# Edge matrix on GpSimd in four pieces, layer-0 score rows read from their PSUM bank, fewer fillers, new turns

## The diff under test

The step `edges` leaves VectorE's list; GpSimd gets `edges0` to `edges3`, one block of 128 rows each. The layer-0 score row is no longer copied: VectorE reads it from PSUM bank 1, and TensorE turns unit 1 into that bank only after the four logit steps. The fillers behind turned rows go (4 and 3 products at two norms of each graph). All four tables of turns are new.

```diff
-KEEP_WARM = {"heads": 2, "norm1": 8, "turned1": 4, "norm2": 6, "turned2": 3}
+KEEP_WARM = {"heads": 2, "norm1": 8, "norm2": 6}
...
-    + norm(2, ["stats2_3"]) + ["edges", "half2", "rows2", "kinds", "h0", ...
+    + norm(2, ["stats2_3"]) + ["half2", "rows2", "kinds", "h0", ...
 SCALAR_STEPS = (
-    rows(0) + ["dst0", "values0", "u0", ...
+    rows(0) + ["values0", "u0", ...
-GPSIMD_STEPS = ["var0", "var1", "var2", "relu2", "var3", "g0_old", "g1_old", "g2_old"]
+GPSIMD_STEPS = ["var0", "var1", "edges0", "edges1", "edges2", "edges3", "var2", "relu2", "var3", "g0_old", "g1_old", "g2_old"]
...
     "gpsimd": (
-        1, 1, 1, 1, 2, 2, 2, 2, 1, 1, 1, 1,
+        1, 1, 1, 1, 1, 1, 2, 2, 3, 3, 2, 2, 1, 1, 1, 1,
     ),
...
+        def spread_row(p, head):
+            return p.spread[:, head - 1, :] if head else p.banks[1][:, :]
...
+                elif step[:5] == "edges":
+                    c = int(step[5])
+                    pool.wait_ge(p.mask0_ready, C)
+                    pool.wait_ge(p.mask1_ready, 1)
+                    pool.wait_ge(p.count_ready, 1)
+                    g.tensor_scalar(p.edges[:, c, :], p.adj_i[:, c, :], 0.0, 0.0, ALU.is_equal, ALU.is_equal).then_inc(p.edges_ready, 1)
...
             def spread_of(p, head):
                 act.wait_ge(p.dst_ready, head + 1)
-                if head == 1:
-                    act.wait_ge(p.logits_ready, C)
-                s.activation(p.spread[:, max(head - 1, 0), :], p.banks[head % 2 if head else 1][:, :],
-                             ACT.Copy).then_inc(p.dst_copied, 1)
+                s.activation(p.spread[:, head - 1, :], p.banks[head % 2][:, :], ACT.Copy).then_inc(p.dst_copied, 1)
...
             def masked_max(p, unit, head, c):
-                last = v.tensor_tensor_reduce(out=..., in0=p.spread[:, max(head - 1, 0), :],
+                last = v.tensor_tensor_reduce(out=..., in0=spread_row(p, head),
...
-                v.scalar_tensor_tensor(row, p.spread[:, max(head - 1, 0), :], p.s1_lift[:, head, c:c + 1], row, ALU.min,
+                v.scalar_tensor_tensor(row, spread_row(p, head), p.s1_lift[:, head, c:c + 1], row, ALU.min,
...
-                elif step == "edges":
-                    dve.wait_ge(p.mask0_ready, C)
-                    dve.wait_ge(p.mask1_ready, 1)
-                    dve.wait_ge(p.count_ready, 1)
-                    v.tensor_scalar(p.edges[:, :, :], p.adj_i[:, :, :], 0.0, None, ALU.not_equal).then_inc(p.edges_ready, 1)
...
             def turn_rows(p, n):
-                if n in NORMS_ON_SCALAR:
-                    keep_warm(f"turned{n}", p.banks[3])
...
             def turn_probs(p, unit):
                 if unit == C:
-                    pe.wait_ge(p.dst_copied, HEADS)
+                    pe.wait_ge(p.dst_copied, H1)
                 elif unit >= 2:
                     pe.wait_ge(p.pT_copied, unit - 1)
+                elif unit == 1:
+                    pe.wait_ge(p.logits_ready, C)
...
                 elif part == "agg":
                     if r == 0:
-                        pe.wait_ge(p.edges_ready, 1)
+                        pe.wait_ge(p.edges_ready, C)
```

More of the change, by code:

```diff
@@ L59 @@
     + ["stats2_1", "rden1_2", "scaled2", "joined2", "stats2_2", "rden1_3", "scaled3", "joined3"]
-    + norm(2, ["stats2_3"]) + ["edges", "half2", "rows2", "kinds", "h0", "h1", "w0", "h2", "w1", "h3", "w2", "w3", "x3"] + norm(3, ["stats3"])
+    + norm(2, ["stats2_3"]) + ["half2", "rows2", "kinds", "h0", "h1", "w0", "h2", "w1", "h3", "w2", "w3", "x3"] + norm(3, ["stats3"])
     + rounds(("split",), "agg", "joint_r", "joint_n", "joint_z", "mix", "state", "turn"))
 SCALAR_STEPS = (
-    rows(0) + ["dst0", "values0", "u0", "u1", "t0", "u2", "t1", "u3", "t2", "t3"] + rows(1) + ["count", "dst1", "dst2", "dst3", "dst4"]
+    rows(0) + ["values0", "u0", "u1", "t0", "u2", "t1", "u3", "t2", "t3"] + rows(1) + ["count", "dst1", "dst2", "dst3", "dst4"]
     + [s for n in UNITS1 for s in [f"v{n}"] + [f"q{n - 1}"] * (n > 0) + [f"a{n // 4 - 1}"] * (n > 1 and n % 4 == 1)] + ["q15", "a3"]
@@ L78 @@
     "vector": (
[4 rows of a table removed]
[4 rows of a table added]
     ),
     "scalar": (
[3 rows of a table removed]
[3 rows of a table added]
     ),
     "tensor": (
-        3, 1, 1, 2, 1, 1, 7, 6, 1, 2, 5, 4, 1, 1, 1, 1, 10, 1, 3, 1, 1, 1, 2, 1, 1, 2, 1, 2, 2, 2,
-        1, 2, 1, 8, 1, 2, 1, 2, 4, 1, 1, 4, 3, 5, 6, 1, 2, 5, 1, 2, 3, 1, 4, 3, 1, 4, 3, 1, 4, 7,
-        1, 1,
+        4, 2, 6, 2, 2, 6, 1, 2, 5, 4, 1, 2, 3, 2, 4, 1, 1, 4, 2, 1, 4, 1, 1, 1, 6, 2, 1, 3, 1, 5,
+        1, 3, 1, 1, 4, 1, 1, 4, 3, 5, 6, 1, 2, 5, 1, 2, 3, 1, 4, 5, 1, 2, 3, 1, 4, 7, 1, 1,
     ),
     "gpsimd": (
-        1, 1, 1, 1, 2, 2, 2, 2, 1, 1, 1, 1,
+        1, 1, 1, 1, 1, 1, 2, 2, 3, 3, 2, 2, 1, 1, 1, 1,
     ),
@@ L516, in _ @@
                 step_of(graphs[graph], step)
-                if (graph, step) == (0, "dst0"):
+                if (graph, step) == (0, "rows0"):
                     bias_rows()
-                if (graph, step) == (0, "dst0"):
                     for r in range(LAYERS):
@@ L625, in masked_max @@
                 mask = p.mask1 if head else p.mask0
-                last = v.tensor_tensor_reduce(out=p.probs[:, unit // 4 % 2, unit % 4, :], in0=p.spread[:, max(head - 1, 0), :],
+                last = v.tensor_tensor_reduce(out=p.probs[:, unit // 4 % 2, unit % 4, :], in0=spread_row(p, head),
                                               in1=mask[:, c, :], scale=1.0 / LIFT, scalar=-3e38,
@@ L667, in attention @@
                     if n == 0:
-                        dve.wait_ge(p.dst_copied, 1)
+                        dve.wait_ge(p.dst_ready, 1)
                     dve.wait_ge(p.mask0_ready, n + 1)
@@ L706, in attention @@
                     if c == 0:
-                        dve.wait_ge(p.dst_copied, head + 1)
+                        dve.wait_ge(p.dst_copied, head)
                     if unit == 0:
@@ L863, in _ @@
                     gated(p, int(step[1]), step[3:], chain)
-                elif step[:6] in ("scaled", "joined") or step in ("rows2", "edges", "kinds", "x3") or step[0] in "hw":
+                elif step[:6] in ("scaled", "joined") or step in ("rows2", "kinds", "x3") or step[0] in "hw":
                     session(p, step, chain)
@@ L929, in spread_of @@
                 elif head > 2:
-                    pe.wait_ge(p.dst_copied, head - 1)
+                    pe.wait_ge(p.dst_copied, head - 2)
                 t.matmul(p.banks[head % 2 if head else 1][:, :], dst_rep[:, head, :], p.hT[:, :], start=True,
```

## What the kernel has to compute

```python
h = relu(layernorm(x)); x = x + L0(h, adj)     # one-head graph attention
h = relu(layernorm(x)); x = x + L1(h, adj)     # four-head graph attention
h = relu(layernorm(x)); x = x + L2(h, adj)     # session attention: sigmoid of h a h^T, chosen by adj
h = relu(layernorm(x)); x = x + L3(h, adj)     # three rounds of gated aggregation

# L0, L1: per head
e = leaky_relu(s1[:, :, None] + s2[:, None, :], 0.2)
att = softmax(where(adj == 0, -inf, e)) @ Wh
# L3
A = (adj != 0)
for i in range(3):
    m = h @ weight[i]
    aggr = einsum('bst,bsd->btd', A, m)
    h = gru_cell(aggr, h)
```

## The kernel as it stood

| what | value |
|---|---|
| time, median of 3 runs | 168.66 us (167.72 to 171.99) |
| the profiled execution: its own time | 168.07 us |
| the profiled execution: span in the profile | 166.1 us (cores: 164.5 to 166.1) |
| busy: TensorE, VectorE, ScalarE, GpSimd | 139.5, 135.3, 109.2, 33.5 us |
| chain that ended last, by engine | DVE 43%, PE 39%, ACT 5%, DMA 5%, issue 4%, POOL 2% |
| copies of score rows on ScalarE (L408) | x10, 594 ns each |
| power for the norms on GpSimd (L358) | x8, mean 1521 ns |
| fillers (L889) | x44 pieces recorded, 11.0 us in all |

### One profiled run, no edit

The page is one execution under the profiler, slowest core; times in us unless marked ns, Lnnn a source line. Parts: engine busy times, 40 slices in busy tenths (PEclk is TensorE's granted clock), DMA queues, the critical chain, the costliest instruction groups (busy, mean ns, idle before and its releaser), DMA issues.

```text
span 166.1 us, 2805 instructions; the slowest of 8 cores (164.5 to 166.1 us)
## 1 busy us (share of the span) xinstructions
PE 139.5 (84%) x958; PEld 101.0 (61%) x960; DVE 135.3 (81%) x410; ACT 109.2 (66%) x228; POOL 33.5 (20%) x45
## 2 busy tenths in 40 slices
PE   6968697899989574595976989698699999999992
PEld 2435486777536253484764653558578878888871
DVE  0089999996999999999999849789887685785671
ACT  3003489976577996999999956483349567666630
POOL 2052300098500000000000525500352033031100
PEclk9999999999999999569999999999999999999999
DMA  3899930000000000000000000000000000000004
GB/s 68 223 318 311 312 117 0 0 0 2 4 0 2 0 0 0 4 0 0 4 0 2 6 0 0 0 6 0 0 4 0 0 0 0 0 4 0 0 0 126
DMA packets 4622, 6.28 MB, mean 38 GB/s; under 512 B 256, under 2 KB 2304, under 8 KB 4608
## 3 DMA queue, kind: packets, MB, share of 16 engines
q1 hardware_dynamic: 4464, 5.84, 11.7%
q10 hardware_dynamic: 144, 0.27, 0.6%
HBM read 5.58 MB, written 0.52 MB: 37 GB/s over the span
## 4 chain that ended last, share of the span: by engine, by line
DVE 43%; PE 39%; ACT 5%; DMA 5%; issue 4%; POOL 2%; DVEq 0%
DVE probs L626 15%; DVE probs L636 13%; PE bank L1055 5%; PE bank L1052 5%; PE bank L1053 5%; DMA xin<-in_x 5%; PE bank L953 4%; PE bank L889 3%; PE bank L1079 3%; PE bank L1082 3%; DVE stats L596 2%; PE bank L919 2%; PE bank L1038 2%; POOL rstd L358 1%; PE bank L941 1%
## 5 line engine op out<-in xcount | busy, mean ns | idle before, releaser
L941 PE MATMUL bank<-ident,probs 128*128 128x128 f32 x160 | 25.3, 295 | 10.4 <-ACT probs L416 10.4
L416 ACT ACTIVATE probs<-probs,shift 128x512 f32<-128x512 f32 x40 | 28.7, 719 | 2.2 <-DVE shift L655 2.1
L358 POOL TENSOR_TENSOR rstd<-var_eps,power 128x4 f32<-128x4 f32 x8 | 12.2, 1521 | 89.4 <-DVE var_eps L610 89.3
L636 DVE SCALAR_TENSOR_TENSOR probs<-spread,s_lift,probs 128x512 f32<-128x512 f32 x40 | 29.5, 743 | 0.0
L941 PEld LDWEIGHTS bank<-ident,probs 128*128 128x128 f32 x160 | 19.7, 152 | 15.6 <-issue 10.9
L626 DVE CUSTOM_DVE_ANT_0 probs<-spread,mask 128x512 f32<-128x512 f32 x40 | 26.8, 683 | 0.2 <-ACT spread L408 0.2
L425 ACT ACTIVATE pT<-bank 128x512 f32<-128x512 f32 x40 | 23.1, 592 | 2.1 <-PE bank L941 2.1
L402 ACT ACTIVATE hT<-bank 128x512 f32<-128x512 f32 x8 | 4.8, 597 | 14.0 <-PE bank L919 13.9
L596 DVE BATCH_NORM_STATS2 stats<-xin 128x6 f32<-128x128 f32 x16 | 4.0, 282 | 8.5 <-DMA xin<-in_x 8.4
L889 PE MATMUL bank<-ones_h 128*128 128x512 bf16 x44 | 11.0, 379 | 0.0
L931 PE MATMUL bank<-hT,dst_rep 128*128 128x512 f32 x20 | 10.4, 615 | 0.7 <-ACT hT L402 0.7
(11 more groups left out here) (159 smaller groups left out, 310.1 us busy)
## 6 DMA issues: line engine op xcount, KB each, us to landing
adj_i<-in_adj SPq DMA_DIRECT2D x8, 256.0 KB, 10.0
adjt_i<-in_adj_t SPq DMA_DIRECT2D x2, 1024.0 KB, 13.3
weights_sb<-in_weights SPq DMA_DIRECT2D x1, 579.0 KB, 11.2
xin<-in_x SPq DMA_DIRECT2D x2, 256.0 KB, 9.1
out<-pT SPq DMA_DIRECT2D x2, 256.0 KB, 2.4
weights_sb<-in_weights ACTq DMA_DIRECT2D x1, 261.0 KB, 6.3
```

What stands on the lines that cost most here:

```text
L358: g.tensor_tensor(p.rstd[:], p.var_eps[:], power[:], op=ALU.pow).then_inc(p.rstd_ready, 1)
L416: s.activation(row, row, ACT.Exp, bias=p.shift[:, head, c:c + 1], accum_out=p.den[:, head, c:c + 1]).then_inc(p.probs_ready, 1)
L636: v.scalar_tensor_tensor(row, p.spread[:, max(head - 1, 0), :], p.s1_lift[:, head, c:c + 1], row, ALU.min, ALU.subtract, reverse1=True).th ...
L941: last = t.transpose(p.banks[unit % 2][:, j * P:(j + 1) * P], p.probs[:, unit // 4 % 2, unit % 4, j * P:(j + 1) * P], ident[:])
```

## Measured

The kernel now needs 1.6% more time.

The kernel with the change takes 170.83 us (170.52 to 171.19, 4 runs), against 168.22 us for the kernel before. The ratio is 1.0165, with a 95% interval from 1.0128 to 1.0203: 2.6 us slower by the medians. The time lies above the predicted range. As a ratio it is slower by 1.65%, which is still within the 2% that the prediction held most likely (0.55), though the interval reaches just past 2%; a gain was forecast and a loss came. The ratios leave disturbed runs out and the medians do not; run again beside the experiments, the kernel before has medians of 168.46 us (the first four experiments) and 168.40 us (the last two).

What follows compares the result with a forecast made beforehand. VectorE was taken to bound most of the first 90 us, TensorE the last stage. Gains 0.8 + 0.5 + 1.2 + 0.2 + 0.5 less 0.8 gave 2.4 us: from 168.66 to 166.2 us, between 163.8 and 168.8.

Steps and rivals of the forecast that it cites:

- Where the kernel is bound: VectorE sets the pace for most of the first 90 us, TensorE in the last stage; between, waits hop between engines.
- the size of that contention: Eight GpSimd pieces, made long before the rounds, contend with a full VectorE: 0.1 us each, 0.8 us lost in all.
- its sentence on how the time could come out near 172 us: Pieces stretch VectorE's full stage 0.4 us each, lower clock costs 2 us, gain 2 us; slower by over 2%: 0.08.
- The two edge steps that leave VectorE: End of attention, ahead of VectorE's norm halves: removing 1.22 us each gains 0.8 us for graph 1, 0.5 for graph 0.
- The missing fillers: Fillers behind turned rows lie on the chain at three places, 2.16 us; dropping them gains 1.2 us.
- the new order: New order of turns on the engines: a gain of 0.5 us, called a guess.
- The uncopied score rows: Two 594 ns copies leave ScalarE at the start, when VectorE is nearly full anyway: a gain of 0.2 us.

Runs made afterwards that it cites:

- the first four experiments: The changed kernel with edge step back on VectorE (168.45 us), fillers back (171.32 us), old turn order (169.92 us); kernel before with pieces alone moved (169.32 us).
- the last two: The changed kernel with the edge matrix in one GpSimd step per graph (176.97 us), and with no engine making it (168.65 us).

## Afterwards

### Why the prediction was wrong

The main cause of the outcome: GpSimd's edge pieces hold VectorE up in the stage where VectorE is the limit. With the edge step put back on VectorE and all the rest of the change kept, the kernel took 168.45 us, a ratio of 1.0009 (0.9987 to 1.0030) to the kernel before, against 170.83 us with the pieces. The trace shows it directly: beside the six pieces between 49 and 62 us six VectorE instructions are each 0.4 us too long, and a seventh piece costs 0.3 us, 2.7 us in all.

GpSimd's powers, one at each norm of each graph, mark the stages. The lines are those of graph 0's norms 1, 2 and 3 (the norms are counted from 0, one ahead of each layer), first in the kernel before (core 4), then in the kernel after (core 3):

```profile
33.12 1.75 POOL L358 TENSOR_TENSOR rstd<-var_eps,power 128x4 f32<-128x4 f32 x1 [14.71 <-DVE var_eps L610]
...
91.36 1.45 POOL L358 TENSOR_TENSOR rstd<-var_eps,power 128x4 f32<-128x4 f32 x1 [46.78 <-DVE var_eps L610]
...
117.01 1.40 POOL L358 TENSOR_TENSOR rstd<-var_eps,power 128x4 f32<-128x4 f32 x1 [9.93 <-DVE var_eps L610]
```

```profile
33.15 1.01 POOL L360 TENSOR_TENSOR rstd<-var_eps,power 128x4 f32<-128x4 f32 x1 [14.60 <-DVE var_eps L614]
...
94.10 1.47 POOL L360 TENSOR_TENSOR rstd<-var_eps,power 128x4 f32<-128x4 f32 x1 [31.71 <-DVE var_eps L614]
...
118.33 1.40 POOL L360 TENSOR_TENSOR rstd<-var_eps,power 128x4 f32<-128x4 f32 x1 [9.17 <-DVE var_eps L614]
```

The length of each stretch in us, median of the eight cores of the profiled execution (the two in the middle agree within 0.3 us on all cores, the first varies by 2 to 3 us from core to core):

| kernel | to norm 1 | norm 1 to 2 | norm 2 to 3 | norm 3 to the end |
|---|---|---|---|---|
| before | 32.3 | 58.2 | 25.65 | 49.3 |
| after, with the whole change | 33.0 | 61.0 | 24.22 | 50.7 |
| after, edge step back on VectorE | 32.7 | 58.3 | 24.79 | 49.3 |
| after, fillers put back | 32.7 | 61.0 | 24.97 | 49.3 |
| after, edge step on no engine | 32.6 | 58.3 | 24.22 | 49.4 |
| after, old order of turns | 32.0 | 61.3 | 24.65 | 49.2 |
| after, edge matrix in one GpSimd step per graph | 33.1 | 67.0 | 24.22 | 49.4 |
| before, pieces alone moved | 32.3 | 60.6 | 24.66 | 49.2 |

From norm 1 to norm 2 the whole change costs 2.7 us, as much as the holds, and this goes when the pieces go.

Point by point:

- Where the kernel is bound, VectorE up to about 90 us and TensorE in the rounds, was right, and so was the worry that GpSimd's work would contend with a full VectorE.
- The failing step is the size of that contention, which the prediction "put at 0.1 us for each piece, 0.8 in all". It measured 0.4 us for a piece that meets a busy VectorE, 2.7 us in all. The prediction had this very figure, 0.4 us a piece, only in its sentence on how the time could come out near 172 us, and did not count it in its sum. The trace of before held the warning: beside GpSimd's small steps at 35 us a pair of norm instructions took 1.11 us, and without them, at 94 us, 0.60 us:

```profile
35.49 1.11 DVE L617 TENSOR_SCALAR hn<-x,moments,rstd 128x128 f32<-128x128 f32 x2
...
94.25 0.60 DVE L617 TENSOR_SCALAR hn<-xin,moments,rstd 128x128 f32<-128x128 f32 x2
```

  I had the price of the eight pieces on GpSimd (14 to 16 us; it was 17.2) and should have taken the hold on VectorE from such a pair as well.
- The two edge steps that leave VectorE were counted as worth 1.3 us. The power did fall, from 2.29 to 1.40 us, as forecast. In the stretch from norm 2 to norm 3 the part was worth 1.0 us in the old order (25.65 to 24.66) and 0.6 us in the new one (24.79 with the step on VectorE, 24.22 with it on no engine). It did not reach the time: with no edge step on any engine the kernel took 168.65 us, ratio 1.0040 (0.9995 to 1.0085), and its slowest core had lost its share to a lower clock. With the pieces alone moved on the kernel before, the loss was 0.7% (1.0048 to 1.0101), less than the 2.5 us of holds seen there. The term had the right sign but was too large for this kernel.
- The missing fillers (products that only keep TensorE busy) were counted at 1.2 us. In the same stretch the new order takes 24.97 us with them and 24.22 us without, 0.75 us less; the old order takes 24.66 and 24.65, nothing less. The trace shows one reason: the eight products behind the turned rows of graph 1 now wait 0.26 us for an operand from VectorE, with other products ahead of them. A filler on the chain of waits hides the wait that would take its place. In the time nothing of it is seen: putting the fillers back into the changed kernel moved it from 1.0165 to 1.0195, within the intervals.
- The uncopied score rows were counted at 0.2 us and the new order at 0.5 us. On the fastest core of each execution the way from GpSimd's first power to its third took 23.1 us before, 22.7 us with the score rows uncopied in the old order, and 23.7 us in the new order. So the rows are worth about 0.4 us there, and the new order, a gain in the sum, costs about 1.0 us in this stage. Together with the missing fillers, these parts brought nothing to the time: that is the kernel with only the edge step put back, at a ratio of 1.0009.
- The same sentence on a time near 172 us also let TensorE's clock fall in new places, and that was half right. The granted clock did fall at a new place, and 16 products near the end of the session layer took 3.36 to 3.63 us instead of 2.05 on five of the eight cores. On these five the stretch behind norm 3 is 50.7 to 51.0 us, on the other three 49.4 to 49.5, near the 49.1 to 49.5 of before; as the slowest core is one of the five, this is 0.6 us of that execution (169.0 against 168.4 us). With the fillers back the 16 products took 2.05 us on all eight and the time was 171.32 us; with the old order and no fillers, also 2.05 on all eight. So it is not the main cause of the loss. The three cores that kept the clock have spans of 167.7 to 168.4 us, still 2 us or more above the 165.45 us median of before. From 60 to 70 us the clock was lower too, 0.59 against 0.83 before (each on the slowest core), but VectorE was busy 10.00 of 10 us there in both, and the holds alone make up what that stage lost.
- In sum, 3.2 us of gains were counted and none arrived in the time: 1.4 us came between norm 2 and norm 3 and went again in the first stage and to the clock. Of cost 0.8 us was counted where 2.7 was seen. That makes 3.2 + 1.9 = 5.1 us, against 5.0 us between the change that was forecast (2.4 us faster) and the one that came (2.6 us slower). Against the forecast time of 166.2 us it is 4.6 us, as the forecast started from 168.66 us and not from 168.22.

The Trainium skill, "SBUF — State Buffer", section "Who interferes with whom", says that a VectorE instruction with two SBUF inputs contends with a GpSimd instruction that reads SBUF. The trace agrees: the masked maximum reads two SBUF operands and took 1.09 us instead of 0.68 beside a piece. The same section says that in a two-port mode of VectorE whoever comes first has the shared ports for the whole instruction and the other fully blocks. Here the measurement shows less than that, and no trace shows the mode of an instruction. With the matrix in one GpSimd step of 7.11 us, the record of a norm half that is 0.60 us of work did last 7.39 us, to the end of that step, but VectorE began its next instruction 2.6 us before the step ended. The masked maximum was let go after 4.97 us, 2.0 us before its GpSimd step ended, and beside the quarter pieces it was held 0.4 us of about 2.

What stays open: what the new order is worth in the time by itself (169.92 us with the old one and 170.83 with the new, intervals overlapping), by what rule a hold ends, and why the clock falls on some cores and not on others.

### What to carry to other kernels

An idle GpSimd is no free place for work while VectorE is full: here each piece of about 2 us, 128 x 512, cost VectorE 0.4 us, more than the 0.3 us (1.22 / 4) that VectorE needed for the piece itself. Before moving a step, look in the trace at a VectorE instruction beside a GpSimd one and at its twin without, and multiply the difference by the number of pieces; and ask whether the step that is moved filled a wait, as this one did in part. If GpSimd must work beside VectorE, small steps are far better than one large one: 170.83 us against 176.97 us.

### What the runs showed of the hardware

- The hold of GpSimd on VectorE was 0.4 us for a step on 512 columns that took about 2 us, the same for VectorE instructions of 4 and of 512 columns, and at most once per piece. For a step of 7.1 us on 2048 columns VectorE lost 4.5 us at a norm half, although the record of that instruction lasted 7.39 us, and 4.3 us at a masked maximum. All instructions that were held for 0.4 us read two operands from SBUF.
- The zero-or-one matrix from int32 to fp32r costs GpSimd 1.91 to 2.48 us per 128 x 512, where VectorE makes four times as much in 1.22 us: six times slower or more.
- A masked maximum with one operand in PSUM takes as long as with both in SBUF: 682 ns in the kernel after, 683 ns in the kernel before.
- The same 16 products took 2.05 us on three cores and 3.36 to 3.63 us on the other five of one execution of the kernel after; the granted clock of the 6 us around them was 1.00 on one of the three and 0.72 on one of the five.
